# Three bias vectors loaded as rows and spread by products with ones, and new orders of work on four engines, in a GNN layer

## The chip, the cores and the metric

One Trainium2 chip, all 8 cores. Each core has its own 8 of the 64 graphs and all of the weights, and no core talks to another. The metric is the device time of the slowest core, in microseconds (us). Engines: TensorE (PE), VectorE (DVE), ScalarE (ACT), GpSimd (POOL), SyncE (SP, here only the issuer of DMAs). Each engine runs its own list of instructions in order.

## What is computed

One layer of a transformer over graphs of 128 nodes, hidden size 256, 8 heads of 32, feed-forward size 1024. Everything is fp32 at the borders; most products are split by hand into a rounded upper part (`hi`, type fp32r) and a remainder (`lo`), three fp32r products for one.

```python
nx = layernorm(x, ln1_g, ln1_b)
q, k, v = nx @ Wq + bq, nx @ Wk + bk, nx @ Wv + bv      # 8 heads of 32
scores = where(adj_mask, q @ k.T / sqrt(32), -1e9)
x = x + softmax(scores) @ v @ Wo + bo
nx = layernorm(x, ln2_g, ln2_b)
return x + gelu(nx @ W1 + b1) @ W2 + b2
```

## The kernel before

A core's 8 graphs are worked as 4 pairs (256 tokens). For pair i the steps are, with the function on TensorE in brackets: layer norm 1 (DVE `pair_stats`, `variances`, `pair_norm`; POOL `inv_std`), transposes (`transposed`, L886), their copy to SBUF with gain and shift (ACT `transposed_out`, L408; for pair 0 `first_upper`, L415, and `first_transposed_out`, L420), the split of that (DVE `upper_half`, POOL `lower_half`, L291), keys and queries (`second_keys`, `keys`, `queries`: L896, L902), values (`values`, L868), scores (`scores`, L950). Then for each graph g and each half k of its heads: scale, mask and row minimum (DVE `scores_out`, L634), exponentials with sums (ACT `exps`, L439), reciprocals (DVE `reciprocals`), scaling (POOL `normalise`, L308), transposes of the weights (`weights_transposed(g, k)`, L964), whose copies to SBUF are ACT `weights_out(g)` (L447) for half 0 and DVE `weights_out(g)` (L648) for half 1. One PSUM bank carries all these transposes, so each waits for the copy of the one before. Then `weighted_values` (L977), `out_projection` (L987), residual, layer norm 2, `transposed_2`, `n2_out` (ACT), `split_2` (DVE, L693 and L695), `up` (L1029), two `gelu` passes (ACT), `split_h` (DVE), `down` (L1048), `outputs` (DVE).

Every engine's program is a hand-written list of these calls, which interleaves the four pairs. Semaphores carry the data dependences, and nothing is reordered at run time.

The biases of Wv, Wo and W2 are added along the free axis, so they are needed as a full [128, 256] tile with the same row on each partition. Before, three DMAs with `partition_broadcast(P)` (L251, L254, L260) write `bv_rows`, `bo_rows`, `b2_rows`, 128 KB each. Their users are DVE `values_out(i)` (L622), POOL `add_out_bias(i)` (L315) and POOL `add_mlp_bias(i)` (L336). SP issues in this order: half of x pair 0, `columns`, wq, adj 0 to 1, x pair 1, wv, adj 2 to 7, bv, x pair 2, wo, bo, w1, x pair 3, w2, b2. ACT's queue issues the other half of pair 0 and wk.

Weights of the projections are split as they land: ACT `weights_hi(n)` (L401), then DVE or POOL `weights_lo` (L658, L296). `warm_up` (L873) multiplies the identity by itself into an unused bank.

Of the kernel before, what the change touches and what calls it, by code (L numbers as in the profile page):

```python
# [10 lines left out]
P = 128  # L11
# [5 lines left out]
def build_gnn_layer(nc, x, adj, columns, wq, wk, wv, bv, wo, bo, w1, w2, b2, out):  # L17
# [26 lines left out]
    with ctx:  # L44
# [25 lines left out]
        bv_rows = sb("bv_rows", [P, H])  # L70
        bo_rows = sb("bo_rows", [P, H])
        b2_rows = sb("b2_rows", [P, H])
# [95 lines left out]
        bo_in = sem("bo_in")  # L168
        bv_in = sem("bv_in")
        b2_in = sem("b2_in")  # L170
# [63 lines left out]
        def _(sp):  # L234
# [10 lines left out]
            sp.dma_start(cols[:, :], columns).then_inc(cols_in, 16)  # L245
            load_wide(qkv_raw[:, Q, :, :], wq, qkv_in[Q])
# [4 lines left out]
            sp.dma_start(bv_rows[:, :], bv.partition_broadcast(P)).then_inc(bv_in, 16)  # L251
            load_pair(2)
            load_wide(wo_sb[:, :, :], wo, wo_in)
            sp.dma_start(bo_rows[:, :], bo.partition_broadcast(P)).then_inc(bo_in, 16)  # L254
# [5 lines left out]
            sp.dma_start(b2_rows[:, :], b2.partition_broadcast(P)).then_inc(b2_in, 16)  # L260
# [12 lines left out]
        def _(pool):  # L273
            nc.gpsimd.memset(ident[:, :], 0.0).then_inc(id_zero, 1)
            pool.wait_ge(id_zero, 1)
# [36 lines left out]
            def add_out_bias(i):  # L312
                pool.wait_ge(bo_in, 16)
# [18 lines left out]
            def add_mlp_bias(i):  # L332
                pool.wait_ge(b2_in, 16)
# [9 lines left out]
            masks(0)  # L343
            inv_std(1)
            masks(1)
            masks(2)
            masks(3)
            weights_lo(V, slice(0, 2))
            inv_std(2)
            lower_half(1)  # L350
            add_out_bias(0)
            normalise(0, 0)
            normalise(0, 1)
            lower_half(2)
            normalise(1, 0)
            mlp_lower(0)
            normalise(1, 1)
            inv_std(3)
            normalise(2, 0)
            add_out_bias(1)  # L360
            normalise(2, 1)
            normalise(3, 0)
            lower_half(3)
            add_out_bias(2)
            normalise(3, 1)
            normalise(4, 0)
            inv_std2(0)
            normalise(4, 1)
            mlp_lower(1)
            mlp_lower(2)  # L370
            mlp_lower(3)
            normalise(5, 0)
            normalise(5, 1)
            normalise(6, 0)
            add_mlp_bias(0)
            mlp_lower(4)
            inv_std2(1)
            normalise(6, 1)
            add_mlp_bias(1)
            normalise(7, 0)  # L380
            normalise(7, 1)
            add_out_bias(3)
            mlp_lower(5)
            inv_std2(2)
            add_mlp_bias(2)
# [6 lines left out]
        def _(act):  # L392
# [69 lines left out]
            def gelu(i, f):  # L462
# [11 lines left out]
                if n > 1:  # L474
                    act.wait_ge(h_lo_done, n - 1)
                nc.scalar.activation(h_sb[:, n % 2, :], sums_of, ACT.Gelu,  # L476
                                     bias=b1_cols[:, f:f + 1]).then_inc(gelu_done, 1)

            weights_hi(K)
            first_upper()  # L480
            first_transposed_out()
            weights_hi(Q)
            weights_hi(V)
# [717 lines left out]
```

## Time and profile before

| | us |
|---|---|
| median of 3 runs | 107.68 (107.46 to 107.81) |
| the profiled execution, device time | 108.15 |
| its span on the slowest core (core 3) | 106.4 |
| spans of the 8 cores | 104.5 to 106.4 |
| PE busy on core 3 | 98.1 |
| DVE busy | 77.1 |
| ACT busy | 74.4 |
| POOL busy | 51.2 |

The span runs from a core's first to its last instruction. The profiled execution took 1.75 us more than its slowest core's span. PE's busy time counts a matmul up to its modelled end, so that the distance from one start to the next says more than the busy share.

### The profile page before, as it was taken

The numbers are of one execution on the slowest core, as the hardware profiler recorded it, in microseconds if no ns is written. First come the engines' busy times: TensorE is split into PE (matmuls) and PEld (weight loads), VectorE is DVE, ScalarE is ACT, GpSimd is POOL, SyncE is SP. The second block draws the span as 40 slices with busy tenths as digits, with TensorE's granted clock in tenths as the row PEclk, the third lists the DMA queues.
The fourth block names the chain that finished last, engine by engine and source line by source line (L and its number), as shares of the span: only waits on it lengthen the run. The fifth ranks groups of instructions, "written<-read, shape, count | busy, mean of one in ns | idle before, by whom it ended". The sixth has DMA issues, their size and how long they took to land.

```text
span 106.4 us, 2777 instructions; the slowest of 8 cores (104.5 to 106.4 us)
## 1 busy us (share of the span) xinstructions
PE 98.1 (92%) x938; PEld 91.9 (86%) x938; DVE 77.1 (72%) x295; ACT 74.4 (70%) x241; POOL 51.2 (48%) x56
## 2 busy tenths in 40 slices
PE   4978996998969999998999999999999999999990
PEld 4956985986859899887989998999999999999990
DVE  0469769799797998999998788696937865301831
ACT  3238049998999979889219996587599994506900
POOL 2024857749978795977966596743600000000000
PEclk9999999999999999999999999999999999999998
DMA  2975999930000000000000000000000203000022
GB/s 46 267 203 76 243 228 246 359 116 5 0 6 0 0 6 3 0 0 0 0 6 3 3 0 6 0 0 3 6 0 0 99 0 105 0 0 0 2 103 99
DMA packets 5486, 5.96 MB, mean 56 GB/s; under 512 B 608, under 2 KB 5216, under 8 KB 5472
## 3 DMA queue, kind: packets, MB, share of 16 engines
q1 hardware_dynamic: 5056, 5.39, 18.6%
q10 hardware_dynamic: 416, 0.39, 1.3%
q8 instruction: 8, 0.13, 0.5%
q14 instruction: 6, 0.05, 0.1%
HBM read 4.73 MB, written 1.05 MB: 54 GB/s over the span
## 4 chain that ended last, share of the span: by engine, by line
PE 72%; DVE 9%; DMA 9%; SPq 3%; issue 3%; POOL 1%; DVEq 0%; POOLq 0%
PE bank L1048 21%; PE bank L1029 20%; DMA xs<-in_x 9%; PE bank L964 7%; PE bank L987 5%; PE bank L868 4%; PE bank L977 4%; PE bank L896 4%; DVE pw L634 3%; PE bank L902 2%; PE bank L950 2%; DVE pT L648 2%; PE bank L1001 2%; DVE stats L573 1%; POOL nt_lo L291 1%
## 5 line engine op out<-in xcount | busy, mean ns | idle before, releaser
L439 ACT ACTIVATE pw<-pw,min_z 128x128 f32<-128x128 f32 x64 | 24.8, 392 | 1.8 <-DVE min_z L634 1.8
L709 DVE TENSOR_TENSOR h_lo<-h_sb,h_hi 128x256 fp32r<-128x256 f32 x32 | 14.4, 458 | 12.4 <-ACT h_sb L476 12.3
L308 POOL TENSOR_TENSOR pw<-pw,rinv 128x512 f32<-128x512 f32 x16 | 16.8, 1058 | 7.0 <-DVE rinv L642 7.0
L1029 PE MATMUL bank<-n_hi,mlp_hi 128*128 128x256 f32 x64 | 18.9, 295 | 0.0
L1048 PE MATMUL bank<-mlp_hi,h_hi 128*128 128x256 f32 x64 | 18.2, 284 | 0.0
L1029 PE MATMUL bank<-n_lo,mlp_hi 128*128 128x256 f32 x64 | 18.0, 281 | 0.0
L1029 PE MATMUL bank<-n_hi,mlp_lo 128*128 128x256 f32 x64 | 18.0, 281 | 0.0
L1048 PE MATMUL bank<-mlp_lo,h_hi 128*128 128x256 f32 x64 | 17.9, 280 | 0.0
L1048 PE MATMUL bank<-mlp_hi,h_lo 128*128 128x256 f32 x64 | 17.9, 279 | 0.0
L634 DVE CUSTOM_DVE_ANT_0 pw<-bank,mask_add 128x128 f32<-128x128 f32 x64 | 14.3, 282 | 0.0
L472 ACT ACTIVATE h_hi<-bank,cols 128x256 fp32r<-128x256 f32 x16 | 8.0, 498 | 6.3 <-PE bank L1029 6.3
L1029 PEld LDWEIGHTS bank<-n_hi,mlp_hi 128*128 128x128 f32 x64 | 12.1, 188 | 0.3 <-issue 0.2
L439 ACT ACTIVATION_READ_ACCUMULATOR pw<-pw,min_z 128x1 f32 x64 | 12.2, 190 | 0.0
L1029 PEld LDWEIGHTS bank<-n_hi,mlp_lo 128*128 128x128 f32 x64 | 12.1, 189 | 0.0
L1048 PEld LDWEIGHTS bank<-mlp_lo,h_hi 128*128 128x128 f32 x64 | 12.0, 188 | 0.0
L1048 PEld LDWEIGHTS bank<-mlp_hi,h_hi 128*128 128x128 f32 x64 | 12.0, 188 | 0.0
L1029 PEld LDWEIGHTS bank<-n_lo,mlp_hi 128*128 128x128 f32 x64 | 12.1, 188 | 0.0
L1048 PEld LDWEIGHTS bank<-mlp_hi,h_lo 128*128 128x128 f32 x64 | 12.0, 188 | 0.0
L322 POOL TENSOR_TENSOR mlp_lo<-mlp_raw,mlp_hi 128x512 fp32r<-128x512 f32 x8 | 10.5, 1320 | 2.3 <-DVE mlp_hi L664 2.3
L964 PE MATMUL bank<-ident,pw 128*128 128x128 f32 x64 | 9.9, 278 | 1.0 <-DVE pT L648 0.9
L896 PE MATMUL bank<-nt_hi,wqkv_hi 128*128 128x256 f32 x32 | 8.9, 304 | 1.6 <-ACT nt_hi L415 0.7
L964 PEld LDWEIGHTS bank<-ident,pw 128*128 128x128 f32 x64 | 7.0, 140 | 2.3 <-issue 1.5
(80 smaller groups left out, 234.2 us busy)
## 6 DMA issues: line engine op xcount, KB each, us to landing
mlp_raw<-in_w SPq DMA_DIRECT2D x2, 1024.0 KB, 13.9
xs<-in_x SPq DMA_DIRECT2D x3, 256.0 KB, 9.7
out<-xs SPq DMA_DIRECT2D x3, 256.0 KB, 2.2
qkv_raw<-in_wk ACTq DMA_DIRECT2D x1, 256.0 KB, 4.0
qkv_raw<-in_wq SPq DMA_DIRECT2D x1, 256.0 KB, 5.2
qkv_raw<-in_wv SPq DMA_DIRECT2D x1, 256.0 KB, 6.4
wo_sb<-in_wo SPq DMA_DIRECT2D x1, 256.0 KB, 11.1
out<-xs SPq DMA_DIRECT2D x2, 128.0 KB, 1.7
```

What stands on the lines that cost most here:

```text
L308: nc.gpsimd.tensor_tensor(pw[:, u, hs, :], pw[:, u, hs, :], rinv[:, u, hs].unsqueeze(2).to_broadcast([P, HPT, S]), ALU.mult).then_inc(p_do ...
L322: nc.gpsimd.tensor_tensor(mlp_lo[:, n, part], mlp_raw[:, n, part], mlp_hi[:, n, part].bitcast(FP32), ALU.subtract)\
L439: nc.scalar.activation(pw[:, u, h, :], pw[:, u, h, :], ACT.Exp, bias=min_z[:, u, h:h + 1], scale=-1.0, accum_out=sums[:, u, h:h + 1]).then ...
L472: nc.scalar.activation(h_hi[:, n % HB, :], sums_of, ACT.Gelu, bias=b1_cols[:, f:f + 1]).then_inc(h_hi_done, 1)
L634: nc.vector.tensor_tensor_reduce(out=pw[:, u, h, :], in0=s_ps[j][:, g % 2, k, :], in1=mask_add[:, g, :], scale=-SCALE, scalar=3e38, op0=AL ...
L709: nc.vector.tensor_tensor(h_lo[:, n % HB, :], h_sb[:, n % 2, :], h_hi[:, n % HB, :].bitcast(FP32), ALU.subtract).then_inc(h_lo_done, 1)
L868: mm = nc.tensor.matmul(dst, a(k), b(k), start=(n == 0), stop=(n == len(terms) - 1))
L896: nc.tensor.matmul(dst, w[:, n, k, m * P:(m + 1) * P], nt_hi[:, i % 2, k, :], start=(k == 0 and w is wqkv_hi), stop=False)
L964: mm = nc.tensor.transpose(pt_ps[:, h, :], pw[:, g % NB, HPT * k + h, :], ident[:, :])
L987: mm = nc.tensor.matmul(wo_ps[:, b, :], oT[:, b, k, :], wo_sb[:, k, :], start=(k == 0), stop=(k == KT - 1))
L1029: mm = nc.tensor.matmul(up_ps(i, f), a[:, k, outs], b[:, i % 2, k, :], start=(n == 0), stop=(n == len(terms) - 1))
L1048: mm = nc.tensor.matmul(y_ps(i, j), a[:, n % HB, toks], b[:, f, :], start=(f == 0 and u == 0), stop=(f == FT - 1 and u == 2))
```

## The change

1. Loads. The three broadcast DMAs go. In their place three DMAs of 1 KB each load bv, bo and b2 into one partition (`bias_one`, [1, 3, 256]). They are issued on SP right after `columns`, ahead of wq and everything else.
2. Spreading. A row of ones (`ones_one`, [1, 128], a memset on POOL) is multiplied with these rows on PE: one fp32 product of 512 columns (bv and bo) into bank 2 and one of 256 columns (b2) into bank 3, called between the two upper halves of pair 0's keys. ACT copies both to SBUF (`bias_rows_out(0)`, `bias_rows_out(1)`). The users wait for `rows_done`, and pair 0's scores, which write banks 2 to 5, wait for it too.
3. `WARM[2]`, two warm-up products, moves from ahead of pair 0's scores to ahead of pair 0's keys.
4. The lists of PE, ACT, DVE and POOL are written anew in many places.

```diff
@@ sync
             sp.dma_start(cols[:, :], columns).then_inc(cols_in, 16)
+            for n, row in enumerate((bv, bo, b2)):
+                sp.dma_start(bias_one[:, n, :], row.partition_broadcast(1)).then_inc(bias_in, 16)
             load_wide(qkv_raw[:, Q, :, :], wq, qkv_in[Q])
...
-            sp.dma_start(bv_rows[:, :], bv.partition_broadcast(P)).then_inc(bv_in, 16)
...
-            sp.dma_start(bo_rows[:, :], bo.partition_broadcast(P)).then_inc(bo_in, 16)
...
-            sp.dma_start(b2_rows[:, :], b2.partition_broadcast(P)).then_inc(b2_in, 16)
@@ gpsimd
+            nc.gpsimd.memset(ones_one[:, :], 1.0).then_inc(ones_done, 1)
...
             def add_out_bias(i):
-                pool.wait_ge(bo_in, 16)
+                pool.wait_ge(rows_done, 1)
...
             masks(0)
+            add_out_bias(0)
             inv_std(1)
             masks(1)
             masks(2)
-            masks(3)
             weights_lo(V, slice(0, 2))
+            lower_half(1)
             inv_std(2)
-            lower_half(1)
-            add_out_bias(0)
             normalise(0, 0)
             normalise(0, 1)
+            masks(3)
+            normalise(1, 0)
             lower_half(2)
-            normalise(1, 0)
+            normalise(1, 1)
             mlp_lower(0)
-            normalise(1, 1)
@@ scalar
+            def bias_rows_out(n):
+                act.wait_ge(rows_mm, n + 1)
+                if n == 0:
+                    nc.scalar.activation(bias_rows[:, 0:2, :], halves_of(2), ACT.Copy).then_inc(rows_done, 1)
+                else:
+                    nc.scalar.activation(bias_rows[:, 2, :], bank[3][:, 0:H], ACT.Copy).then_inc(rows_done, 1)
...
             weights_hi(K)
+            weights_hi(Q)
             first_upper()
             first_transposed_out()
-            weights_hi(Q)
+            bias_rows_out(0)
             weights_hi(V)
+            bias_rows_out(1)
             keys_out(0, [0])
             keys_out(0, [1])
+            exps(0, 0, 1)
             transposed_out(1)
-            exps(0, 0, 1)
             exps(0, 1, 8)
             keys_out(1)
             exps(1, 0, 2)
             exps(1, 2, 4)
             transposed_out(2)
+            weights_out(0)
             queries_out(1)
-            weights_out(0)
             exps(1, 4, 8)
+            weights_out(1)
             exps(2, 0, 7)
-            weights_out(1)
@@ vector
             first_query_out(0)
+            first_query_out(1)
             pair_norm(1)
-            first_query_out(1)
+            scores_out(0, 0)
             pair_stats(2)
-            variances(2)
-            scores_out(0, 0)
             upper_half(1)
             scores_out(0, 1)
+            reciprocals(0, 0)
+            variances(2)
             scores_out(1, 0)
+            values_out(0)
+            pair_norm(2)
@@ tensor
+            def spread_biases():
+                pe.wait_ge(ones_done, 1)
+                pe.wait_ge(bias_in, 48)
+                nc.tensor.matmul(bank[2][:, :], ones_one[:, :], bias_one[:, 0:2, :], start=True, stop=True)\
+                    .then_inc(rows_mm, 1)
+                nc.tensor.matmul(bank[3][:, 0:H], ones_one[:, :], bias_one[:, 2, :], start=True, stop=True)\
+                    .then_inc(rows_mm, 1)
...
             def scores(i, ks=range(KT)):
                 if i > 0:
                     pe.wait_ge(z_done, 2 * HEADS * i)
+                else:
+                    pe.wait_ge(rows_done, 2)
...
             transposed(0)
+            warm_up(WARM[2])
             project_upper(K, k_ps(0, 0), 0, 0)
+            spread_biases()
             project_upper(K, k_ps(0, 1), 0, 1)
...
-            warm_up(WARM[2])
             scores(0, [0])
+            scores(0, [1])
             transposed(1)
-            scores(0, [1])
             values(0)
             second_keys()
             queries(1)
             transposed(2)
+            weights_transposed(0, 0)
             values(1)
-            weights_transposed(0, 0)
+            weights_transposed(0, 1)
             scores(1)
-            weights_transposed(0, 1)
+            weights_transposed(1, 0)
             keys(2)
-            weights_transposed(1, 0)
+            weights_transposed(1, 1)
             queries(2)
-            weights_transposed(1, 1)
             weighted_values(0)
```

The lists go on in this way to the end of the kernel; further down DVE's `weights_out(4)` moves ahead of `split_2(0)`, ACT's `heads_out(3)` moves one `gelu` ahead, and DVE's `outputs(0)` and `outputs(2)` move three `split_h` or so back.

## Rows read from the trace of the kernel before

**Rows 1.** page of the profile: span, busy time of the engines, exponentials of ACT

```profile
span 106.4 us, 2777 instructions; the slowest of 8 cores (104.5 to 106.4 us)
...
PE 98.1 (92%) x938; PEld 91.9 (86%) x938; DVE 77.1 (72%) x295; ACT 74.4 (70%) x241; POOL 51.2 (48%) x56
...
L439 ACT ACTIVATE pw<-pw,min_z 128x128 f32<-128x128 f32 x64 | 24.8, 392 | 1.8 <-DVE min_z L634 1.8
```

**Rows 2.** spans and granted clock of the cores

```profile
core 0: 104.8 us, clock 0.997
...
core 3: 106.4 us, clock 0.997
...
core 5: 105.7 us, clock 1.000
```

**Rows 3.** who PE waited for on core 0: total us, times, longest

```profile
PE bank L977 <- DVE pT L648: 1.0, 1, 1.0
...
PE bank L964 <- DVE pT L648: 0.7, 1, 0.7
PE bank L964 <- ACT pT L447: 0.4, 1, 0.4
```

**Rows 4.** core 0, PE in order of time: start, duration, what

```profile
7.79 0.36 PE L896 MATMUL bank<-nt_hi,wqkv_hi 128*128 128x256 f32 x1 [0.70 <-ACT nt_hi L415]
...
10.00 0.39 PE L896 MATMUL bank<-nt_hi,wqkv_hi 128*128 128x256 f32 x1 [0.30 <-POOL wqkv_lo L296]
...
11.52 0.61 PE L873 MATMUL bank<-ident 128*128 128x128 f32 x4
12.05 0.73 PE L950 MATMUL bank<-k_sb,q_sb 32*128 32x128 f32 x16
...
14.11 0.50 PE L868 MATMUL bank<-wqkv_hi,nt_hi 128*128 128x256 f32 x2
...
17.06 0.74 PE L902 MATMUL bank<-nt_lo,wqkv_hi 128*128 128x256 f32 x4 [0.35 <-POOL nt_lo L291]
...
22.95 0.36 PE L896 MATMUL bank<-nt_hi,wqkv_hi 128*128 128x256 f32 x1
...
28.61 1.08 PE L977 MATMUL bank<-pT,v_sb 128*32 128x128 f32 x32 [0.98 <-DVE pT L648]
...
48.29 0.66 PE L964 MATMUL bank<-ident,pw 128*128 128x128 f32 x4 [0.70 <-DVE pT L648]
```

**Rows 5.** core 0, ACT in order of time

```profile
7.08 0.56 ACT L415 ACTIVATE nt_hi<-bank,cols 128x256 fp32r<-128x256 f32 x1 [1.23 <-PE bank L886]
...
8.24 0.62 ACT L401 ACTIVATE wqkv_hi<-qkv_raw 128x512 fp32r<-128x512 f32 x1
...
26.28 0.57 ACT L447 ACTIVATE pT<-bank 128x512 f32<-128x512 f32 x1
```

**Rows 6.** core 0, chain that ended last: start, duration, what

```profile
32.13 1.10 PE bank L950 x32
...
33.92 1.82 PE bank L987 x8
```

**Rows 7.** core 0, tile bo_rows: POOL's addition of the Wo bias

```profile
L315 POOL TENSOR_TENSOR xs<-xs,bo_rows x4: 1276/1294/1298, 17.0 to 60.2; 128x512 f32<-128x512 f32 x4
```

**Rows 8.** core 0, DMA issues: size and us from issue to landing

```profile
qkv_raw<-in_wq SPq DMA_DIRECT2D x1, 256.0 KB, 5.3
...
adj_u<-in_adj SPq DMA_DIRECT2D x1, 32.0 KB, 5.0
```

**Rows 9.** core 0, DMA issues of SP: start, duration of the issue

```profile
1.63 0.43 SPq L242 DMA_DIRECT2D qkv_raw<-in_wq  x1
```

**Rows 10.** core 0, DVE in order of time

```profile
12.67 0.74 DVE L573 BATCH_NORM_STATS2 stats<-xs 128x6 f32<-128x256 f32 x2
...
14.20 0.29 DVE L634 CUSTOM_DVE_ANT_0 pw<-bank,mask_add 128x128 f32<-128x128 f32 x1
```

**Rows 11.** core 3, DVE in order of time: the statistics of pair 2

```profile
14.28 0.75 DVE L573 BATCH_NORM_STATS2 stats<-xs 128x6 f32<-128x256 f32 x2 [1.14 <-DMA xs<-in_x]
```

## What the change should do to the time

> **What bounds the kernel now.** I began with the page [rows 1]: PE is busy for 98.1 of 106.4 us, and its granted clock averages 0.997 of the full 2.4 GHz [rows 2]. So whatever PE does not have to wait for comes off the end, and whatever is added to PE in a stretch where it is saturated comes on top. Next the cores [rows 2]: they do the same work and end at 104.8 (core 0) to 106.4 us (core 3), so the metric is one undisturbed core's time plus an excess of the unluckiest core. Core 0 is my model of the undisturbed one. The waits of PE on core 0 [rows 3, 4] say what is left to gain: 0.7 us for the first copy of the transposes, 0.35 for POOL's lower half of pair 1, and 0.4 + 0.7 + 1.0 us for copies of the transposed weights by ACT and DVE. Nothing is listed for the MLP half. In PE's order of time [rows 4] the last of them ends at 48.29 us: the work from there on is back to back, so a shift reached at 50 us is passed on to the end.
>
> The stretch that the change writes anew runs, on core 0, from pair 0's first keys at 7.79 us to `weighted_values(0)` at 28.61 us [rows 4]. I walked the new lists through it with the durations of the old trace: an exponential each 0.39 us [rows 1], and for PE's steps the distances from one start to the next, 0.47 us for an upper half, 0.24 for a lower one, 1.42 for keys, queries or values of a pair, 1.1 for scores, 0.44 for four transposes. The times in parts 4 and 5 leave out the delay of part 2, which comes on top.
>
> **1. The loads.** Three issues of about 0.43 us each [rows 9] are put on SP ahead of wq and everything behind it; one (bv) goes ahead of x pair 2, two more behind it. So wq, adj, x pair 1 and wv are issued 1.27 us later. wq was issued at 1.63 [rows 9] and landed 5.3 us later [rows 8], at 6.9. Bounds of its new landing: 6.9, if the data ahead of it (x pair 0 and wk) kept the DMA engines occupied anyway and only the order matters, and 8.2, if the whole shift of the issue is passed on. I take 7.1, since a 32 KB load issued half a microsecond after wq took 5.0 us as well [rows 8], that is, loads landed in a queue's order rather than by their own size. The 384 KB that are no longer written come off a backlog that no wait of core 0 shows; on core 0 that is worth nothing. The three bias rows, the last issued at 2.5 us, are in by 7.5 us even with the 5.0 us of that 32 KB load, ahead of their use at 8.3.
>
> **2. ACT's order.** `weights_hi(Q)` now stands ahead of `first_upper`. It took 0.62 us, and behind it ACT handles the copy that PE waits for, which began at 7.08 [rows 5]; PE's first key product followed 0.71 us behind that [rows 4, 5]. With wq at 7.1 ACT is free at about 7.7: PE starts 0.6 us later, at 8.4. Bounds: 0 (wq in by 6.4) and 1.7 (wq at 8.2). This is the one wait that the change adds on a path that sets the end; queued behind it on ACT are both copies of pair 0's transposes. In return POOL and DVE get wq's upper half more than a microsecond sooner, which ends PE's pause ahead of the queries (10.00 in [rows 4]).
>
> **3. The products with ones.** The nearest rows are the output projection, four fp32 products of 256 columns in 1.82 us, 0.45 each, and the scores, sixteen products of 128 columns with 32 rows in 1.10 us, 0.07 each [rows 6]. The new ones stream 512 and 256 columns, three times 256: 3 x 0.45 = 1.35 us by the first row, 6 x 0.07 = 0.4 us by the second. I take 1.35, because the scores come in fours that use different rows of the array, and these two come alone. The Trainium skill has a rule on this in "TensorE: Matmul & The Clock Gate", "Part 2: What happens when you issue a matmul": loading the weights goes by their columns and streaming takes one column of the moving operand at a time, and the count of rows plays no part. By that rule the price is that of full products, by the scores' row it would be a third of it, and the sum 0.3 us lower at most (last rival); no row of this trace has a product of a single row.
>
> What covers it: before, PE got from 7.79 to the first scores at 12.05, 4.26 us [rows 4]. In that lie the pause ahead of the queries (0.3) and the two warm-up products (11.52 to 12.05, 0.53), which now run while PE waits for the first copy, and some tenths of waiting for the lower half. The new list needs two upper halves of 0.47, the rows 1.35, the lower halves 0.47 and the queries 1.42: 4.2 us. So part 3 costs nothing, because it takes the place of idle time. Without that cover it would cost 0.9.
>
> **4. POOL.** `add_out_bias(0)`, 1.29 us [rows 7], is moved ahead of `inv_std(1)`, two `masks` and `weights_lo(V)`, all of which now wait for ACT's copy of the rows as well. One mask of 0.4 is moved back and wq's lower half starts 1.2 us sooner, so that `weights_lo(V)` ends at 14.1 as before and `values(0)` starts at 14.15 against 14.11 [rows 4]: nothing. Pair 1's norm is not late, since DVE takes the second queries ahead of it.
>
> **5. DVE and the first softmax.** `scores_out(0, 0)` no longer stands behind the statistics of pair 2 (12.67) and starts at 13.4 instead of 14.20 [rows 10]; `lower_half(1)` ends 0.25 us sooner, so the lower keys start at 16.8 instead of 17.06 [rows 4]. From there: queries to 18.7, transposes of pair 2 held by `pair_norm(2)` to 19.3, first weight transposes and `values(1)` to 21.2, `weights_transposed(0, 1)` at 21.5 (held by ACT), `scores(1)` 22.2 to 23.3 (held by `queries_out(1)`, which now stands behind `weights_out(0)`). Then `weights_transposed(1, 0)`, and `keys(2)` begin at 23.75, where the old order, which had those four transposes of 0.44 us still ahead, began them at 22.95 [rows 4]: the new order is here 0.35 us behind. But ACT's `weights_out(1)`, which began at 26.28 behind the seven exponentials of graph 2 [rows 5], now stands ahead of them and runs at 23.9; `weights_transposed(1, 1)` follows at 25.2, DVE's copy at 25.9, and `weighted_values(0)` needs only the end of `queries(2)`, at 27.1 instead of 28.61. I allow 0.3 us for gaps between instructions that the walk leaves out: a gain of 1.2 us here.
>
> **6. From there to the end.** The wait of 0.7 us for DVE's copy [rows 3] is ended by `weights_out(4)` now ahead of `split_2(0)`; in its place I find 0.6 us of the same kind and 0.25 for `split_2(0)`: nothing. The orders further down move work on engines with slack; `heads_out(3)` ahead of a `gelu` costs ACT some 3 us of standing, of which PE sees nothing, as its next need of ACT is 8 us away. Nothing is added. If that slack is gone, the price is what PE then waits.
>
> **Sum.** -1.2 (order) + 0.6 (ACT behind wq) = -0.6 on an undisturbed core. Then the excess of the slowest one. On core 3 the statistics of pair 2 waited for their load until 14.28, against 12.67 on core 0 [rows 10, 11], and stood ahead of the scores. Now this load is wanted at about 14.9 (with part 2's 0.6 us), so such lateness costs nothing. In the profiled execution that takes core 3 down by 1.6 at most, less 0.4 of late start, and leaves core 5 (105.7) as the slowest: 105.7 - 0.6 = 105.1, and with the 1.75 us around the span 106.85 against its own 108.15. The median run, 107.68, has a slowest span of about 105.9, and not every run owes it to pair 2: I take 0.3 for this. 107.68 - 0.6 - 0.3 = 106.8 us.
>
> **The rivals.**
> - Better than forecast: wq lands by 6.4 to 6.9 us and the lighter queues take most of the excess. 107.68 - 1.2 - 0.7 = 105.8. For it: PE's waits are that large [rows 3]. Against it: wq is issued later, not sooner. 0.18.
> - The waits only change their names: PE's copies come early, but it then stands for `queries_out(1)` and `pair_norm(2)` longer than walked, or the MLP half shows new waits. Half of the 1.2 is lost: 107.68 - 0.6 + 0.6 - 0.3 = 107.4, within the noise. For it: ACT's copy at 26.28 followed on exponentials without a pause [rows 5], so ACT itself is full there and the new order only chooses whom it lets wait. Against it: the walk found slack of 0.6 us ahead of `weighted_values(0)`. 0.15.
> - Slower: SP's three extra issues hold back wq fully, and ACT stands at `weights_hi(Q)` with `first_upper` behind it. wq lands at 8.2, PE starts its keys at 9.5 instead of 7.8, +1.7; with -1.2 that is +0.5, 108.2 us; it decides from a landing at about 8.0 on, and the cores where wq is unlucky by another 0.3 us are now the slowest. For it: 5.0 and 5.3 us from issue to landing whatever the size [rows 8], which would also fit a fixed latency. 0.17.
> - The change does not do what it says, that is, the two products take far less than 1.35 us: then PE is early at the scores, but these wait for the queries' copies; 0.3 us at most, so 106.5, inside the forecast's own range and without a chance of its own.
>
> The forecast has 0.50. **Chances.** About 0.3% (0.32 us) is what a measurement of this kernel can tell from no change. Of the forecast's 0.50 the upper 0.03 lie within that; the better case's 0.18 are faster; of the third case's 0.15 I count 0.03 faster, 0.10 within and 0.02 slower; the slower case has 0.17. That gives faster 0.68, within 0.3% 0.13, slower 0.19. Range: from 105.6 (better case, with a little more relief) to 108.1, just short of the slower case's own 108.2, of which half is left out, as is the better case's tail. The forecast's own range is 106.3 to 107.3.
>
> **What would show it.** In the profile of the changed kernel: wq's landing, and the start of `first_upper` within 7.5 to 7.9 us (step 2); the two products' distance in PE's order, 1.35 us, with no wait for the rows ahead of them (1, 3); first scores at about 12.6 on an undisturbed core (3); lower keys of pair 1 at 17.4 (4, 5); `weighted_values(0)` at 28.0 (5), that is 0.6 us earlier than 28.61; after 50 us no wait of PE (6); cores closer together, with pair 2's load no longer on the slowest core's chain. The prediction is wrong if PE waits for `bias_in`, if its first keys come after 9 us, or if new waits appear in the MLP half.

## The result and the profile after

| kernel | median | executions |
| --- | --- | --- |
| before | 107.75 us | 107.46 to 107.82 |
| changed | 109.82 us | 108.98 to 110.72 |

The ratio is 1.0162, with a 95% interval of 1.0115 to 1.0208: the change makes the kernel 1.6% slower, where 106.8 us (105.6 to 108.1) had been forecast. The chip runs a program on all cores in one of two states, and this ratio, like every later one, compares executions in the faster state alone; of the four of the changed kernel the one of 110.72 us is left out. The profiled execution of the changed kernel took 109.33 us, against 108.15 before. Its page, for [rows 1]:

```profile
span 107.5 us, 2789 instructions; the slowest of 8 cores (105.8 to 107.5 us)
...
PE 100.5 (93%) x942; PEld 94.3 (88%) x942; DVE 77.5 (72%) x295; ACT 74.4 (69%) x243; POOL 51.8 (48%) x57
```

PE's busy time rose by 2.4 us, to 100.5. Products that take longer count as busy, so this sum alone cannot say whether PE has more to do or does it more slowly. The spans and the granted clock of the cores, for [rows 2]:

```profile
core 0: 105.8 us, clock 1.000
core 1: 107.0 us, clock 1.000
...
core 7: 107.5 us, clock 0.984
```

Before, one core stood out at 106.4 and the rest lay between 104.5 and 105.7. Now the best core is at 105.8, and five of the eight show a mean clock of 0.98. TensorE's order of time on the slowest core, core 7 (start, duration, line; L915 is `project_upper`, L889 and L891 the two products with ones, L971 the scores), for [rows 4]:

```profile
8.55 0.36 PE L915 MATMUL bank<-nt_hi,wqkv_hi 128*128 128x256 f32 x1 [0.77 <-ACT nt_hi L424]
...
9.19 1.12 PE L889 MATMUL bank<-bias_one,ones_one 1*128 1x512 f32 x2
10.15 0.68 PE L891 MATMUL bank<-bias_one,ones_one 1*128 1x256 f32 x2
10.77 0.58 PE L915 MATMUL bank<-nt_hi,wqkv_hi 128*128 128x256 f32 x1
...
14.76 1.43 PE L971 MATMUL bank<-k_sb,q_sb 32*128 32x128 f32 x32
```

and on core 0, whose clock stayed whole (L905 is `transposed`, L921 `project_lower`, L998 `weighted_values`):

```profile
7.64 0.36 PE L915 MATMUL bank<-nt_hi,wqkv_hi 128*128 128x256 f32 x1 [0.26 <-ACT nt_hi L424]
...
8.28 1.12 PE L889 MATMUL bank<-bias_one,ones_one 1*128 1x512 f32 x2
...
9.77 0.38 PE L915 MATMUL bank<-nt_hi,wqkv_hi 128*128 128x256 f32 x1
...
12.36 1.43 PE L971 MATMUL bank<-k_sb,q_sb 32*128 32x128 f32 x32
...
14.76 0.44 PE L905 MATMUL bank<-ident,nx 128*128 128x128 f32 x2 [0.60 <-DVE nx L600]
...
18.18 0.74 PE L921 MATMUL bank<-nt_lo,wqkv_hi 128*128 128x256 f32 x4 [0.45 <-POOL nt_lo L293]
...
28.88 1.08 PE L998 MATMUL bank<-pT,v_sb 128*32 128x128 f32 x32
```

From the first keys to the first scores core 0 takes 4.72 us and core 7 takes 6.21; before it was 4.26. Here are four slices of core 7 (stretch; length; then busy us and count of PE, weight loads, DVE, ACT and POOL; then the granted clock, DMA share, GB/s):

```profile
9.00:10.00 1.00, 1.00 (x5) 0.53 (x4) 0.98 (x3) 0.00 (x0) 0.24 (x1) 1.00 0.96 282
...
11.00:12.00 1.00, 1.00 (x6) 1.00 (x6) 0.96 (x2) 0.74 (x2) 0.97 (x1) 0.50 0.99 311
12.00:13.00 1.00, 1.00 (x6) 1.00 (x6) 0.34 (x1) 0.55 (x2) 0.90 (x2) 0.50 0.92 251
...
14.00:15.00 1.00, 1.00 (x15) 0.86 (x17) 0.64 (x2) 0.00 (x0) 0.92 (x2) 1.00 0.99 310
```

PE is busy without a gap, and yet its clock is granted at 0.50 of 2.4 GHz, that is 1.2 GHz, in the slices behind the two products. On the five cores it fell at 10.53 to 11.44 us, during the second of these products or behind it. An upper product whose start is followed by the next after 0.12 us at full clock has 0.21 here. Before, no core of the eight had a slice of this stretch below 1.00.

The other two readings. On ACT of core 1 (L410 `weights_hi`, L424 `first_upper`), for [rows 5]:

```profile
7.71 0.63 ACT L410 ACTIVATE wqkv_hi<-qkv_raw 128x512 fp32r<-128x512 f32 x1 [1.89 <-DMA qkv_raw<-in_wq]
8.25 0.55 ACT L424 ACTIVATE nt_hi<-bank,cols 128x256 fp32r<-128x256 f32 x1
```

`weights_hi(Q)` is released by wq's landing at 7.7, the copy that PE needs stands behind it, and the first keys start at 8.94. And on core 0, DVE (L591 the variance of pair 1, two numbers a partition; L600 `pair_norm(1)`; L645 `scores_out(0, 0)`) beside POOL (L317 `add_out_bias(0)`, L298 `weights_lo(V)`, L293 `lower_half(1)`), for [rows 7, 10]:

```profile
10.13 1.31 DVE L591 TENSOR_SCALAR var_eps<-mv 128x2 f32<-128x2 f32 x1
...
12.84 1.87 DVE L600 TENSOR_SCALAR nx<-xs,mv,rstd 128x256 f32<-128x256 f32 x2
14.62 0.28 DVE L645 CUSTOM_DVE_ANT_0 pw<-bank,mask_add 128x128 f32<-128x128 f32 x1
```

```profile
10.12 1.29 POOL L317 TENSOR_TENSOR xs<-xs,bias_rows 128x512 f32<-128x512 f32 x1 [1.84 <-ACT bias_rows L404]
...
13.29 1.27 POOL L298 TENSOR_TENSOR wqkv_lo<-qkv_raw,wqkv_hi 128x512 fp32r<-128x512 f32 x1
16.84 1.28 POOL L293 TENSOR_TENSOR nt_lo<-nt_sb,nt_hi 128x512 fp32r<-128x512 f32 x1 [2.29 <-DVE nt_hi L608]
```

An operation on 128 x 2 elements that took 0.17 us elsewhere takes 1.31 and ends with POOL's addition, and the norm of pair 1 takes 1.87 in place of 0.95 before and of 0.73 on core 7: its second half, from 13.27 on, ends at 14.70, 0.14 behind the end of `weights_lo(V)`. PE's waits on core 0, for [rows 3]:

```profile
PE bank L985 <- DVE pT L659: 1.1, 2, 0.9
PE bank L905 <- DVE nx L600: 0.8, 2, 0.6
PE bank L921 <- POOL nt_lo L293: 0.4, 1, 0.4
```

The 0.6 us within L905 and the 0.4 at L921 are the consequence; in PE's order above they stand in brackets at 14.76 and 18.18.

All eight cores, cut at the same three places of PE's order of time, give the balance (means in us; the places are the first keys, `weighted_values(0)`, PE's last product and the end of the span):

| | first keys at | keys to `weighted_values(0)` | from there to PE's end | PE's end to the end |
| --- | --- | --- | --- | --- |
| before | 7.88 | 21.04 (20.81 to 20.83 on six cores) | 73.59 | 2.64 |
| changed | 8.38 | 21.76 (21.23 on the three cores with a whole clock, 21.9 to 22.1 on the other five) | 73.89 | 2.89 |
| difference | +0.50 | +0.72 | +0.30 | +0.25 |

The mean span grew by 1.76 us, their sum but for rounding. Forecast for the four columns were +0.6, -1.2, 0 and 0, together -0.6. So the question for the experiments is the second column, 1.9 us away from its forecast.

### The profile page after: what moved, and what is told of

Its sections match the earlier page's. It is cut to its first block, busy times and chain, and to the rows that moved or that the text cites. A ratio compares the mean times of both kernels' runs of the same rounds, so it can differ in the third digit from the quotient of the medians.

```text
span 107.5 us, 2789 instructions; the slowest of 8 cores (105.8 to 107.5 us)
## 1 busy us (share of the span) xinstructions
PE 100.5 (93%) x942; PEld 94.3 (88%) x942; DVE 77.5 (72%) x295; ACT 74.4 (69%) x243; POOL 51.8 (48%) x57
## 3 DMA queue, kind: packets, MB, share of 16 engines
HBM read 4.34 MB, written 1.05 MB: 50 GB/s over the span
## 4 chain that ended last, share of the span: by engine, by line
PE 79%; DVE 6%; DMA 4%; ACT 3%; issue 2%; SPq 2%; POOL 1%; DVEq 0%; POOLq 0%
PE bank L1050 22%; PE bank L1069 21%; PE bank L915 7%; PE bank L1008 6%; PE bank L985 6%; DMA qkv_raw<-in_wq 4%; PE bank L921 4%; PE bank L998 4%; PE bank L971 3%; PE bank L879 3%; DVE nt_hi L608 1%; DVE pw L645 1%; ACT pw L448 1%; PE bank L1022 1%; POOL nt_lo L293 1%
## 5 line engine op out<-in xcount | busy, mean ns | idle before, releaser
L720 DVE TENSOR_TENSOR h_lo<-h_sb,h_hi 128x256 fp32r<-128x256 f32 x32 | 13.9, 445 | 13.4 <-ACT h_sb L485 13.4
L645 DVE CUSTOM_DVE_ANT_0 pw<-bank,mask_add 128x128 f32<-128x128 f32 x64 | 14.4, 281 | 0.7 <-PE bank L971 0.7
L915 PE MATMUL bank<-nt_hi,wqkv_hi 128*128 128x256 f32 x32 | 9.5, 317 | 0.9 <-ACT nt_hi L424 0.8
```

The costliest lines, as they stand in the source:

```text
L645: nc.vector.tensor_tensor_reduce(out=pw[:, u, h, :], in0=s_ps[j][:, g % 2, k, :], in1=mask_add[:, g, :], scale=-SCALE, scalar=3e38, op0=AL ...
L720: nc.vector.tensor_tensor(h_lo[:, n % HB, :], h_sb[:, n % 2, :], h_hi[:, n % HB, :].bitcast(FP32), ALU.subtract).then_inc(h_lo_done, 1)
L915: nc.tensor.matmul(dst, w[:, n, k, m * P:(m + 1) * P], nt_hi[:, i % 2, k, :], start=(k == 0 and w is wqkv_hi), stop=False)
```

## The experiments

My theory was that a product over a single row lowers the clock behind it, and that the new orders would gain but for DVE and POOL colliding. The rivals: the orders themselves are the loss; the clock falls because PE started late behind wq; or any fp32 product at that place does it.

### The orders alone, and the rows alone

`a1_orders` undoes one half of the change: the three broadcast loads stand in their old places, the products and ACT's copies are gone, all orders are the new ones.

```diff
-            for n, row in enumerate((bv, bo, b2)):
-                sp.dma_start(bias_one[:, n, :], ...)
+            sp.dma_start(bo_rows[:, :], bo.partition_broadcast(P)).then_inc(bo_in, 16)
...
-            spread_biases()
```

> The orders alone: all new orders of the engines, but the three bias rows are again loaded as broadcasts of 128 KB in their old places, with no products and no copies by ACT. Theory (one-row products drop the clock, early orders make DVE and POOL collide, the last outputs collide): TensorE's granted clock stays at 1.0 on all cores up to 20 us; wq lands before 7.3 on most cores, so the first keys start by 8.2; what is left against before is DVE and POOL in each other's way (+0.3 to +0.5) and the tail (+0.5): 108.5 us, ratio 1.007. Rival 'the orders are the whole loss': 109.8. Rival 'the clock falls because the first keys start late behind wq': clock at 0.5 on most cores here too, 109.5.

Measured: 114.43 us, ratio 1.0575 (1.0514 to 1.0637). Every expectation missed, because I had not followed one wait: `add_out_bias(0)` now stands early on POOL, and with the old loads its row lands late. POOL on core 1:

```profile
17.16 1.26 POOL L315 TENSOR_TENSOR xs<-xs,bo_rows 128x512 f32<-128x512 f32 x1 [8.65 <-DMA bo_rows<-in_bo]
```

Everything behind it on POOL, `inv_std(1)` first, stood for 8.65 us, and so did pair 1. This much follows all the same: the first keys started at 7.85 to 8.34, the scores followed 3.3 to 3.5 us later on all eight cores, and no core lost clock in that stretch (it fell at 14.8 to 17.4 us, while PE stood for the norm of pair 1, or behind that). With POOL's addition that early, the new orders need the early rows.

`a2_rows` is the other half: the kernel before, with the row loads, the two products, ACT's copies (the first ahead of `weights_hi(Q)`) and the waits on them.

> The rows alone: every order of before, but bias rows loaded as single rows ahead of wq, spread by the two products with ones between the first key groups, and copied out by ACT in the places they have after the change. Theory: clock 0.5 for some 3 us behind the products on most cores, +1.3 to +1.8; ACT does not wait for wq here ahead of the keys, so these start at 7.8; 109.2 us, ratio 1.014. Rival 'the orders are the whole loss': 107.7. Rival 'the clock falls because the first keys start late': clock 1.0, 107.9.

Measured: 110.40 us, ratio 1.0203 (1.0146 to 1.026). Without any of the other moves the rows cost about as much as the whole change (the intervals overlap). Seven of eight cores lost clock, though the keys started at 7.46 to 7.99, as early as before: it takes no late start behind wq. The size was above the forecast 1.014, since the first copy of the rows also held back wq's weights on ACT (`weights_hi(Q)` at 9.75 on core 0 in place of 8.24); core 0, with a whole clock, needed 6.08 us from keys to scores.

### One row against 128

I first put such a pair into `a1_orders` (`a3_rows128`, `a4_rows1`); its products read `xs`, which POOL's early addition overwrites without waiting for them, and it gave no times. The next pair reads the identity matrix instead. It adds to the kernel before nothing but two fp32 products between the first two key groups, 512 and 256 columns wide, whose results nobody reads. They differ in the number of rows only.

```diff
+            def extra_products():
+                ends = ident[0:1, :].unsqueeze(1)          # b2_rows1; ident[:, :] in b1_rows128
+                nc.tensor.matmul(bank[2][...], ident[0:1, :], ends.to_broadcast([1, 4, P]), start=True, stop=True)
+                nc.tensor.matmul(bank[3][...], ident[0:1, :], ends.to_broadcast([1, 2, P]), start=True, stop=True)
...
             project_upper(K, k_ps(0, 0), 0, 0)
+            extra_products()
             project_upper(K, k_ps(0, 1), 0, 1)
```

> The kernel before, with two more fp32 products between the first two key groups (512 and 256 columns of the identity matrix, over all 128 partitions), whose results nobody reads; loads and orders are those of before and all is computed. Theory (the one row of the products drops the clock, their time is on the path): products 1.5 us start to start, scores of pair 0 at 13.2 in place of 12.05, clock 1.0 on every core, +1.2, so 108.9 us, ratio 1.011. Rival 'their time is covered' (as predicted for part 3): 107.7. Rival 'any fp32 product there drops the clock': as b2_rows1.

> As b1_rows128, but the same operands over one partition of 128: same columns and durations. Theory: clock at 0.5 for some 3 us behind them on most cores, which costs 1.3 us beyond b1_rows128 on the slowest: 110.2 us, ratio 1.023. Rival 'the rows play no part' (the rule that the prediction cited): the same as b1_rows128.

Measured: 108.20 us and 1.0025 (0.9976 to 1.0074) with 128 rows; 110.56 us and 1.0281 (1.022 to 1.0341) with one. A slice of core 1 with 128 rows:

```profile
12.00:13.00 1.00, 1.00 (x10) 0.89 (x8) 1.00 (x3) 0.00 (x0) 0.84 (x3) 1.00 0.97 320
```

and the same one, with that ahead of it, with one row:

```profile
11.00:12.00 1.00, 1.00 (x8) 1.00 (x7) 0.21 (x2) 0.22 (x1) 0.89 (x2) 0.55 0.94 327
12.00:13.00 1.00, 1.00 (x6) 1.00 (x6) 0.00 (x0) 0.68 (x2) 0.83 (x3) 0.50 1.07 412
```

In these profiled executions all eight cores ran at 1.00 with 128 rows, and every one took 4.74 us from keys to scores (4.73 on one). With one row only two cores kept their clock. Three took 6.7 to 6.9 us, and three, whose clock stayed down for longer, 8.1 to 8.5. Which cores these are changed from one execution to the next, but in all four some were of the worst kind, and the slowest core sets the time. PE was busy all through the three microseconds from the first keys on in both kernels. Counted over all executions, eight cores each, the mean clock was below 0.99 in 23 of 32 cases with one row, in 3 of 80 with 128 rows, and in 5 of 152 in the kernel before. That settles the rival that the rows play no part, and the one that any fp32 product there lowers the clock. How many rows it takes between 1 and 128 was not tried.

The single row is not the only thing that lowers the clock. On core 3 with one row it fell at 8.31, ahead of the products (9.45); all that they can have done there is to keep it down. And in `c2_tail`, a kernel further down with 128 rows, core 7 lost it at 9.96, after PE had stood 1.88 us ahead of its first keys (9.39), the longest such wait in these traces:

```profile
9.00:10.00 1.00, 0.61 (x5) 0.64 (x6) 0.69 (x2) 0.70 (x2) 0.92 (x2) 0.98 0.87 222
10.00:11.00 1.00, 1.00 (x3) 0.48 (x3) 1.00 (x4) 0.00 (x0) 0.08 (x1) 0.50 1.11 280
```

The two cores that kept their clock show a second price: 5.13 us against 4.74. PE of core 1 with 128 rows (L877 and L879 are the extra products):

```profile
8.28 0.36 PE L903 MATMUL bank<-nt_hi,wqkv_hi 128*128 128x256 f32 x1 [0.70 <-ACT nt_hi L415]
...
8.82 1.02 PE L877 MATMUL bank<-ident 128*128 128x512 f32 x2
9.68 0.59 PE L879 MATMUL bank<-ident 128*128 128x256 f32 x2
9.93 0.47 PE L903 MATMUL bank<-nt_hi,wqkv_hi 128*128 128x256 f32 x1
```

The two products start 1.11 us ahead of what follows them; in the changed kernel, with one row, it is 1.49 (8.28 to 9.77), and the product ahead of them is followed after 0.21 in place of 0.12. So a single row makes these products dearer by 0.4 to 0.5 us even at the full clock. The expectation for 128 rows, 1.011, was missed, for two reasons: the products took 1.11 us and not 1.5, and of that only 0.48 reached the scores, in an order that had not been rewritten: the pause ahead of the queries and the waits behind it covered the rest.

### The changed kernel with its products over 128 rows

`b3_after128` is the changed kernel with one repair. The two operands get 128 partitions, all zero but for the first; the output is the same.

```diff
-        bias_one = sb("bias_one", [1, 3, H])
-        ones_one = sb("ones_one", [1, P])
+        bias_one = sb("bias_one", [P, 3, H])
+        ones_one = sb("ones_one", [P, P])
...
+            nc.vector.memset(bias_one[:, :, :], 0.0).then_inc(ones_done, 1)
+            nc.vector.memset(ones_one[:, :], 0.0).then_inc(ones_done, 1)
+            dve.wait_ge(ones_done, 2)
+            nc.vector.memset(ones_one[0:1, :], 1.0).then_inc(ones_done, 1)
```

> The changed kernel, but the products with ones run over 128 partitions: DVE writes zeros under the bias rows and a one only in the first row of the other operand, at the kernel's start; the three row loads wait for these zeros, which holds them and wq back by 0.3. Theory: clock 1.0 on all cores, 1.3 us less than the change on most cores, less 0.3 for wq: 108.8 us, ratio to before 1.010. Rival 'the clock falls for another reason (wq late, DMA load)': 109.8 to 110.1.

Measured: 107.33 us, ratio 0.9949 (0.9924 to 0.9974). The loss of 1.6% turned into a gain of 0.5%, more than I had expected. PE of core 1, to be read against core 0 above:

```profile
7.95 0.36 PE L919 MATMUL bank<-nt_hi,wqkv_hi 128*128 128x256 f32 x1 [0.26 <-ACT nt_hi L424]
...
8.49 1.02 PE L893 MATMUL bank<-bias_one,ones_one 128*128 128x512 f32 x2
...
9.60 0.47 PE L919 MATMUL bank<-nt_hi,wqkv_hi 128*128 128x256 f32 x1
...
12.27 1.43 PE L975 MATMUL bank<-k_sb,q_sb 32*128 32x128 f32 x32
...
27.71 1.08 PE L1002 MATMUL bank<-pT,v_sb 128*32 128x128 f32 x32
```

4.32 us from keys to scores, and 19.76 from keys to `weighted_values(0)`, where the changed kernel takes 21.23 at full clock and the kernel before 20.83. All eight cores lie between 19.76 and 19.78. The 1.47 us are more than the products' own 0.4. The other 1.1 is the collision, which the later queries had brought about: DVE's norm waits for them, and it came 5.20 us behind the first keys on core 0 of the changed kernel and 4.80 here, while `weights_lo(V)` moved only from 5.65 to 5.54. DVE's norm and POOL's `weights_lo(V)` on the same core:

```profile
12.75 0.81 DVE L600 TENSOR_SCALAR nx<-xs,mv,rstd 128x256 f32<-128x256 f32 x2
```

```profile
13.49 1.27 POOL L298 TENSOR_TENSOR wqkv_lo<-qkv_raw,wqkv_hi 128x512 fp32r<-128x512 f32 x1
```

The norm takes 0.81 and is all but through (13.56) when `weights_lo(V)` begins, because it starts 0.74 ahead of it; on core 0 of the changed kernel it started 0.45 ahead, and its second half was caught. The variance still takes 1.05 to 1.13 us beside the addition, but nobody waits for it.

### The place of POOL's addition, and three small repairs

`b4_wqfirst` is the changed kernel with the row loads issued behind wq's.

> The changed kernel with the three row loads issued behind wq instead of ahead of it. Theory: wq lands 1.2 earlier, so ACT's weights_hi(Q) ahead of first_upper holds the first keys back less (start 7.7 to 8.1 on all cores in place of 7.6 to 8.9); rows land by 8.2, in time for the products; clock still 0.5 behind these: 109.2 us, ratio 1.012. Rival 'the wait for wq is made up for later': 109.8.

Measured: ratio 1.0212 (1.0119 to 1.0304), not to be told from the change itself. The first keys started at 7.87 to 8.60 (mean 8.17 against 8.38), but core 4 took 23.38 us from keys to `weighted_values(0)` in place of 21.2, and beside that a gain of 0.2 does not show. The next four kernels therefore build on `b3_after128`.

`c1_pool` puts the addition back behind `lower_half(1)`:

```diff
             masks(0)
-            add_out_bias(0)
             inv_std(1)
...
             lower_half(1)
+            add_out_bias(0)
             inv_std(2)
```

> b3_after128 with POOL's add_out_bias(0) back at its old place, behind lower_half(1). Theory: a quarter microsecond of statistics (the variance's epsilon, 0.17 alone) no longer stands for over 1 us beside POOL's addition, POOL's weights_lo(V) comes 1.3 earlier, PE's wait of 0.5 for it goes: 106.8 us, 0.4 to 0.5 less than b3_after128, ratio 0.991. Rival 'POOL's order plays no part': as b3_after128, 0.995. Against: the addition then stands beside lower_half(1)'s successors and delays inv_std(2) by 1.3, which pair_norm(2) waits for.

> b3_after128 with outputs(2) back behind split_h(3, 4), so that the 256 KB of pair 2 are sent 2.7 earlier. Theory: the last output transfers run alone, PE's end to the end of the span 2.5 in place of 2.7 to 3.0: 0.1 to 0.4 less than b3_after128, ratio 0.993. Rival 'the tail plays no part': 0.995.

> b3_after128 with the three row loads behind wq. Theory: wq lands some 1 us earlier, first keys at 7.7 to 7.9 on all cores in place of 7.9 to 8.7; the slowest core gains 0.5: ratio 0.990. Rival 'the rows then come late for the products': PE waits for them, ratio 0.997 or more.

> c1_pool, c2_tail and c3_wq together. Theory: the gains add up, 1.0 to 1.2 below b3_after128: 106.2 us, ratio 0.985. Rival 'PE bounds it by then': as the best of the three, 0.990.

| kernel | median | ratio to before, 95% interval |
| --- | --- | --- |
| `b3_after128` | 107.33 us | 0.9949 (0.9924 to 0.9974) |
| `c1_pool` | 108.47 us | 1.0046 (1.0016 to 1.0076) |
| `c2_tail` | 107.08 us | 0.9913 (0.9869 to 0.9956) |
| `c3_wq` | 107.23 us | 0.9920 (0.9888 to 0.9951) |
| `c4_all` | 107.91 us | 1.0000 (0.9970 to 1.0030) |

`c1_pool` missed, and with it my idea of what the collision costs. DVE and POOL of its core 1 (L591, then L600 for pairs 1 and 2; L298 `weights_lo(V)`, L285 `inv_std(2)`):

```profile
10.81 0.17 DVE L591 TENSOR_SCALAR var_eps<-mv 128x2 f32<-128x2 f32 x1
...
13.07 1.49 DVE L600 TENSOR_SCALAR nx<-xs,mv,rstd 128x256 f32<-128x256 f32 x2
...
19.94 1.44 DVE L600 TENSOR_SCALAR nx<-xs,mv,rstd 128x256 f32<-128x256 f32 x2
```

```profile
12.82 1.27 POOL L298 TENSOR_TENSOR wqkv_lo<-qkv_raw,wqkv_hi 128x512 fp32r<-128x512 f32 x1
...
19.19 0.71 POOL L285 TENSOR_TENSOR rstd<-var_eps,minus_half 128x2 f32<-128x2 f32 x1
```

The variance is back at 0.17, as I had said. But `weights_lo(V)` came 0.67 us sooner and caught the norm of pair 1 (1.49), and the addition now held `inv_std(2)` until 19.19, so that `pair_norm(2)` came at 19.94 and PE waited a microsecond for it. Keys to `weighted_values(0)`: 20.88 to 20.99 on all cores, 1.1 to 1.2 more than with the early addition. So with the products in place the early addition, which I had priced at nothing, is what the orders' gain hangs on. `c4_all`, with 20.94 to 20.99 for the same distance, lost it again in the same way.

`c2_tail` and `c3_wq` hit their expectations in direction, but the intervals overlap that of `b3_after128`. PE's end to the end of the span is 2.67 in the mean in `c2_tail` (expected 2.5) against 2.80. The trace of `c3_wq` has its first keys at 7.94 to 8.40 instead of 7.81 to 8.74.

### Are the orders worth anything without the rows?

`d1_repaired` is `a1_orders` with the addition at its old place and `outputs(2)` behind `split_h(3, 4)`; `d2_three` is `b3_after128` with the row loads behind wq and the same place of `outputs(2)`; `d3_vfirst` is `d2_three` with `weights_lo(V)` ahead of `masks(1)` and `masks(2)`.

> The new orders with the old broadcast loads and no products (as a1_orders), but with POOL's add_out_bias(0) back behind lower_half(1), where bo has landed, and outputs(2) back behind split_h(3, 4). Theory (the gain of the orders rests on the early addition, and that on the rows): first keys and scores are early (8.0, 11.4), but the norm of pair 2 comes late as in c1_pool; the time saved by having no products (1 us) and the late norm (1.5) cancel: 107.5 us, ratio 0.997. Rival 'the orders alone carry the gain': 106.8, ratio 0.990. Rival 'they lose without the rows': 108.4.

> The changed kernel with three repairs: products over 128 partitions, row loads behind wq, outputs(2) behind split_h(3, 4). POOL's early addition stays. Theory: the gains of b3_after128, c3_wq and c2_tail add up, 106.8 us, ratio 0.990. Rival 'the last two overlap or are nothing': 0.992 to 0.995.

> d2_three with POOL's weights_lo(V) ahead of masks(1) and masks(2): takes PE's wait of 0.5 for it ahead of the values of pair 0 (14.81). Theory: 0.3 to 0.5 less than d2_three, ratio 0.986. Rival: weights_lo(V) then stands beside DVE's pair_norm(1) as a whole, which takes 1.5 in place of 0.8, and the gain goes: 0.990 or more.

Measured: `d1_repaired` 107.69 us, 0.9985 (0.9955 to 1.0015); `d2_three` 106.63 us, 0.9907 (0.9874 to 0.9941); `d3_vfirst` 107.02 us, 0.9934 (0.9906 to 0.9963).

The ratio of `d1_repaired` is the expected one, within the noise of no change, and the cancellation was seen as well: PE is at the scores 1.0 us sooner after its keys and then waits 1.0 us for the norm of pair 2. But it cancels against the kernels with rows, not against before: keys to `weighted_values(0)` is 19.66 to 19.79 us, as short as with the early rows. So the orders do gain their microsecond on each core without the rows, and rows and products buy nothing on PE's path. Not all of it reaches the end: the first keys come 0.34 later than before, and from `weighted_values(0)` to PE's end it is 74.07 in place of 73.59, so that the mean span falls from 105.2 to 104.7, as in `d2_three`. The metric shows still less, for the slowest core lies 0.8 us above the middle one over the executions, as in the kernel before, against 0.4 in `d2_three`. That the late broadcast loads cause this excess was not tried. `d2_three`, which came out as expected (0.990), is the best version, 0.9% below the kernel before: two of its cores,

```profile
core 1: 104.4 us, clock 0.997
...
core 5: 105.2 us, clock 0.998
```

the fastest and the slowest, are 0.8 us apart. `d3_vfirst` went to its rival. DVE's norm and POOL's `weights_lo(V)` on core 1:

```profile
13.34 1.47 DVE L600 TENSOR_SCALAR nx<-xs,mv,rstd 128x256 f32<-128x256 f32 x2
```

```profile
12.90 1.27 POOL L298 TENSOR_TENSOR wqkv_lo<-qkv_raw,wqkv_hi 128x512 fp32r<-128x512 f32 x1
```

Brought forward by two masks, `weights_lo(V)` catches the norm again (1.47 in place of 0.81). PE no longer waits for wv's lower half but for the norm and for `lower_half(1)`, and the distance is 20.0 us on all cores in place of 19.8.

## Why the prediction was wrong

**Part 1, the loads: right.** wq landed 3.8 to 4.9 us after its later issue, at 6.33 to 7.69, 7.1 in the mean, which was the value taken, and no wait for the rows stands ahead of the products. The three issues cost 1.05 us in the mean, not 1.27.

**Part 2, ACT behind wq: right in mechanism and, as a mean, in size.** `first_upper` began at 6.93 on core 0 and 8.25 on core 1; the first keys came 0.5 us later in the mean, where +0.6 was written. On core 0, from which the step was worked out, they came 0.15 us sooner (7.64), because wq landed at 6.33 there. The slower rival had named this very wait, with 1.7 us of it. The largest seen was 1.4, on core 1 (8.94 against 7.53 before). It is a part of the loss, and the smaller one.

**Part 3, the products with ones: this step failed.** It priced two fp32 products at 1.35 us, said that idle time covers them and therefore "part 3 costs nothing". The price was near (1.49), the cover was nearly that: on a core with whole clock keys to scores grew by 0.46. What it put at nothing without a reason is what a product of one row does to the work behind it. From the first keys to `weighted_values(0)` the walk gave 19.6 us; with the products over 128 rows it is 19.77, with one row 21.76 in the mean. On the three cores with whole clock the single row costs 1.5 us there: 0.4 for dearer products and 1.1 for the collision of DVE and POOL that they bring about. On the five cores that lost the clock it costs 2.1 to 2.4: the scores come 1.7 to 1.9 later than over 128 rows, and the norm is hardly caught (0.73 to 0.87). These five set the time of the kernel. The step weighed the Trainium skill's rule that the count of rows plays no part ("TensorE: Matmul & The Clock Gate", "Part 2: What happens when you issue a matmul") only for a price of a third or a whole product. In these runs the rows did count: 0.4 us dearer for one row than for 128, and the granted clock at 0.50 behind it on five of eight cores. The same page's "Part 1: The HAM clock gate (the "warmup" mystery)" says that the gate goes by how busy PE has been; with one row and with 128 the profile shows PE equally busy from the first keys on, and the clock differs, so the busy time of the profile does not tell the two apart, and the measurement stands.

**Parts 4 and 5, POOL, DVE and the first softmax: right in sum, wrong in two terms.** The walk gave 19.6 us from first keys (8.4) to `weighted_values(0)` (28.0). With the products over 128 rows all cores showed 19.77: the gain of some 1.1 us is there. One term was missed even so. Part 4 put the wait for `weights_lo(V)` at nothing; in `b3_after128` PE waits 0.52 us for it, and the values start 6.87 us behind the first keys where the walk had 6.35. That the sum came out near is in part luck: most of this was made up for further on, where 0.3 us had been allowed for gaps. In the changed kernel the gain is not there, since part 4 said of pair 1's norm "is not late" and never asked what POOL's work does to DVE's at the same time. The norm took 1.87 us beside `weights_lo(V)`, the lower keys started at 18.18 (forecast 17.4), `weighted_values(0)` at 28.88 (28.0).

The Trainium skill has this in "SBUF — State Buffer", "🔬 SBUF: two separate sides": DVE and POOL share a pair of ports as a lock, for a whole instruction, and the other one stands; on DVE's side this holds for instructions in a mode that uses both ports, or with two inputs in SBUF. By that rule the norm could have been counted as late from the start, had I laid POOL's list beside DVE's. The trace agrees in the main: the variance of two columns ended with POOL's addition on each core, 1.24 to 1.31 us after it began, and `scores_out`, which reads one of its inputs from PSUM, took 0.29 beside `weights_lo(V)` on core 1 of `b3_after128`, against 0.28 without it. The masks seem to hold the norm too, but they are short: its second half ended 0.15 us behind a mask of 0.51 there (13.56 against 13.41). The page gives the lock to the one that starts first; on core 0 of the changed kernel the half that stood had begun 0.02 us ahead of POOL (13.27 against 13.29), so starts this close do not say who will stand.

**Part 6, to the end: a small miss.** Nothing was said to be added; from `weighted_values(0)` to PE's end it is 73.89 against 73.59 us (74.08 in `b3_after128`). The one wait in it is 0.87 where 0.70 stood, as the part had it (0.6 and 0.25). PE's end to the end of the span took 2.89 in place of 2.64, since the transfer of pair 2's outputs is issued at 101.36 in place of 98.66 (core 0) and meets the last ones (2.70 in `d2_three`, which has it back). Together 0.5 us.

**The excess of the slowest core: right in size, its reason not shown.** The slowest core of `b3_after128` lies 0.4 us above the middle one over the executions that its ratio counts, against 0.8 in the kernel before, and 0.3 was taken off for this. The reason given was that pair 2's statistics no longer stand ahead of the scores. But `d1_repaired` has that order too, and its excess is 0.8. What lowers it stays open. In the changed kernel the clock chose the slowest core anew in each execution. The four columns add up to the mean span: +1.76 us, where the forecast had -0.6.

**The rivals.** "Slower" had the right sign but the wrong cause: without the single row the same kernel, with the same wait for wq, is faster than before. "It does not do what it says" looked for products cheaper than priced, and they were dearer. A rival that the new kind of product changes the engine's state for what follows was missing, and the front rows could have suggested it: the trace before had no product of one row, and an operation that no row shows has an unknown aftermath as well as an unknown price.

## What to carry to other kernels

If a product spreads one row over the partitions, give it 128 rows of operands, zero but for one; that costs two or three small fills at the start and was worth 2.1% here. Where VectorE and GpSimd both work on SBUF, lay their two lists side by side in time: a short operation of one can take as long as the long one of the other that it meets (here VectorE's variance and norm, but not `scores_out`, which reads from PSUM), and moving an operation by half a microsecond can make or undo a wait of a microsecond on TensorE. And a forecast that adds a new kind of instruction needs a rival for what it does to its successors.

## What the runs showed of the hardware

- During or behind two fp32 products over one row, with PE busy all through, TensorE's granted clock fell from 1.00 to 0.50 on five of eight cores, in the changed kernel and again in `b2_rows1` (where it fell on a sixth ahead of the products); with 128 rows it stayed at 1.00 on all eight, in the same place with the same columns (`b1_rows128`). Over all executions of these two kernels the mean clock was below 0.99 in 23 of 32 cases against 3 of 80.
- At full clock the two products, 512 and 256 columns in fp32, took 1.11 us start to start with 128 rows and 1.49 with one.
- The variance operation of VectorE on 128 x 2 elements took 0.17 us alone and 1.05 to 1.31 beside GpSimd's addition on 128 x 512 (changed kernel, `b3_after128`); the norm took 0.73 alone, 0.81 beside GpSimd's masks of 0.4 to 0.5 us and 1.47 to 1.87 where its 1.27 us subtraction caught it.
- wq, issued 1.05 us later in the mean behind three small loads, landed only 0.13 us later: 4.4 us after its issue, against 5.4 before.
